# The last 20 ring tiles of a row-sum matrix product, converted one by one in a loop on ScalarE

## The chip, the cores and the metric

The kernel runs on one core of one Trainium2 chip. The metric is device microseconds of one execution. The median of three runs of the kernel before is 146.16 us.

## The reference

```python
def _L0_rec_ref(entity_idxs, W):                      # (1024, 12500) of zeros and ones, (128, 12500), float32
    entities = jnp.einsum('be,le->bl', entity_idxs, W)
    s = jnp.sum(entity_idxs, axis=1)
    s_safe = jnp.where(s != 0, s, 1.0)
    scale = jnp.where(s != 0, 1.0 / s_safe, 1.0)
    return entities * scale[:, None]                  # (1024, 128)
```

So the 12,500 columns are contracted, and every row of the result is divided by the sum of its row of `entity_idxs`.

## The kernel before, in words

The contraction dimension is cut into tiles of 128 (and a short one of 84). A tile holds 1024 values of x per partition (all rows of the batch) and 128 values of W, in float32. SyncE's queue brings 88 such tiles in 17 transfers ("pieces": twelve of 6 tiles, then 4, 4, 4, 2, 2) into `xw`, a ring of 24 tiles; then four tiles of x alone (88 to 91, one transfer each), and last `x_final`, the x of five more tiles, in eight transfers that are ordered by bank, that is by block of 128 batch rows (`FINAL`). The W of tiles 88 to 91 and of the last five comes early, in `w_last`.

Each tile passes three engines:

- ScalarE copies x from `xw` to `x_ring` in the format that TensorE multiplies (L243, L253). `x_ring` has room for four tiles.
- VectorE splits W into a high part and a rest (`parts`, L312 and L314) and makes a check of the x words that works beside the product (L319). It always works on a unit of two tiles.
- TensorE does 8 matmuls for a tile, one for each bank (L430), into eight banks of `acc`. A column of ones in `parts` gives the row sums.

GpSimd waits for each transfer and adds its tiles to the counter `tiles_in` (L196), on which ScalarE and VectorE wait. ScalarE and VectorE also wait for `products_done`, which TensorE raises after each unit of two tiles, so that they don't overwrite one of the four places of `x_ring` or `parts` that is still read: unit u waits for unit u-2. TensorE waits for each single tile, by `in_ring(t)`, on `parts_ready` and `x_ready`.

On ScalarE tiles 0 to 83 are converted in units of two by a hardware loop (`act.Fori`, L247: one instruction of 2048 elements for each unit), and tiles 84 to 91 by eight instructions of 1024 elements that are written out (L250 to L253). Then ScalarE converts `x_final` bank by bank (`CONVERTED`, L257), and TensorE does its last 40 matmuls with them. VectorE adds up the banks as they become full (L362), takes the inverse of the row sums (L371), and GpSimd, ScalarE and VectorE scale the results (L201, L267, L407), which are stored in four transfers.

Of the kernel before, what the change touches and what calls it, by code (L numbers as in the profile page):

```python
# [12 lines left out]
ACT = mybir.ActivationFunctionType  # L13
# [9 lines left out]
UNIT = 2  # L23
SLOTS = 2
DEEP = SLOTS * UNIT
RING = 24
PIECE = 6
MAIN = 3 * RING
TAIL = (4, 4, 4, 2, 2)
PIECES = (PIECE,) * (MAIN // PIECE) + TAIL  # L30
LOOP = MAIN + sum(TAIL)
X_ONLY = DEEP
# [32 lines left out]
def rec_kernel(nc, loop, ends, out, E):  # L65
    B, L = out.shape
# [12 lines left out]
    def edge(k):  # L79
        at, rows, cols = table[k]  # L80
        return ends[at:at + rows * cols].rearrange("(p f) -> p f", p=rows)

    def piece(k):

        at = FIRST_TILE[k] * P * ROW
        return loop[at:at + PIECES[k] * P * ROW].rearrange("(p j f) -> p j f", p=P, j=PIECES[k])
# [3 lines left out]
    with ExitStack() as ctx:  # L90
        def sb(name, shape, dt):
            return ctx.enter_context(nc.sbuf_tensor(name, shape, dt))

        def sem(name):
            return ctx.enter_context(nc.semaphore(name))

        xw = sb("xw", [P, RING, ROW], F32)
# [3 lines left out]
        x_ring = sb("x_ring", [P, DEEP, B], F32R)  # L101
# [13 lines left out]
        def low(words):  # L115

            return words.bitcast(U16).rearrange("p j (f h) -> p j f h", h=2)[:, :, :, LOW]

        def tiles(words, n):
            return words.rearrange("p (j f) -> p j f", j=n)  # L120
# [10 lines left out]
        tiles_in = sem("tiles_in")  # L131
# [5 lines left out]
        x_ready = sem("x_ready")  # L137
        parts_last_ready = sem("parts_last_ready")
        x_last_ready = sem("x_last_ready")
        products_done = sem("products_done")  # L140
# [24 lines left out]
        def used(u):  # L165

            return u + 3
# [8 lines left out]
        def slot(s):  # L176
            return s % SLOTS * UNIT

        def last_words(c):

            (b, _, j, _), (_, b1, _, j1) = FINAL[CHECKED[c][0]], FINAL[CHECKED[c][1] - 1]
            words = x_final.rearrange("p b j f -> p (b j f)")
            return words[:, (b * LAST + j) * P:((b1 - 1) * LAST + j1) * P]

        @block.gpsimd
        def _(pool):
            nc.gpsimd.memset(parts[:, :, L:PART].bitcast(F32), 1.0)
            nc.gpsimd.memset(parts[:, :, N - 1:N].bitcast(F32), 0.0)
            nc.gpsimd.memset(parts_last[:, :, L:PART].bitcast(F32), 1.0)
            nc.gpsimd.memset(parts_last[:, :, N - 1:N].bitcast(F32), 0.0)  # L190
            nc.gpsimd.memset(one[:, :], 1.0)
            nc.gpsimd.memset(low_max[:, :], 0.0).then_inc(ones_set, 1)

            for k, n in enumerate(PIECES + (1,) * X_ONLY):
                pool.wait_ge(piece_in[k], 16)
                pool.sem_inc(tiles_in, n)  # L196
            for d, (b0, b1) in enumerate(DONE[:POOL_DONE]):
                pool.wait_ge(inverse_done, d + 1)
                pool.wait_ge(y_summed, d + 1)
                for b in range(b0, b1):  # L200
                    nc.gpsimd.tensor_scalar(y[:, b, :], y_sum[:, b, 0:L], row_sum[:, b, 1:2], None,  # L201
                                            ALU.mult).then_inc(y_ready, 1)
# [30 lines left out]
        @block.scalar  # L233
        def _(act):
            act.wait_ge(short_in, 16)
            nc.scalar.activation(x_ring[0:short, SHORT_SLOT, :], xw_short[0:short, 0, 0:B],  # L236
                                 ACT.Copy).then_inc(x_ready, 1)

            def unit(i, s):
                u = SLOTS * i + s  # L240
                act.wait_ge(tiles_in, UNIT * u + UNIT)
                act.wait_ge(products_done, used(u - SLOTS))
                nc.scalar.activation(x_ring[:, slot(s):slot(s) + UNIT, :],  # L243
                                     xw[:, bass.ds(DEEP * i % RING + slot(s), UNIT), 0:B],
                                     ACT.Copy).then_inc(x_ready, UNIT)

            with act.Fori(0, LOOP // DEEP - 1) as i:  # L247
                for s in range(SLOTS):
                    unit(i, s)
            for t in range(LOOP - DEEP, LOOP + X_ONLY):  # L250
                act.wait_ge(tiles_in, t + 1)
                act.wait_ge(products_done, used((t - DEEP) // UNIT))
                nc.scalar.activation(x_ring[:, t % DEEP, :], xw[:, t % RING, 0:B], ACT.Copy).then_inc(x_ready, 1)  # L253

            for k, b, j0, j1 in CONVERTED:
                act.wait_ge(final_in[k], 16)
                nc.scalar.activation(x_last[:, b, j0:j1, :], x_final[:, b, j0:j1, :],  # L257
                                     ACT.Copy).then_inc(x_last_ready, 1)

            words = last_words(NC - 1)  # L260
            nc.scalar.activation(act_out[:, 0:words.shape[1]], low(tiles(words, 1))[:, 0, :], ACT.Copy,
                                 accum_out=low_max[:, UNITS + NC:1 + UNITS + NC]).then_inc(act_checked, 1)

            for d, (b, _) in enumerate(DONE[POOL_DONE:-1], POOL_DONE):
                act.wait_ge(inverse_done, d + 1)
                act.wait_ge(y_summed, d + 1)
                nc.scalar.activation(y[:, b, :], y_sum[:, b, 0:L], ACT.Copy,  # L267
                                     scale=row_sum[:, b, 1:2]).then_inc(y_act_ready, 1)
            b0, b1 = STORES[-1]
            act.wait_ge(y_ready, DONE[POOL_DONE - 1][1])  # L270
            act.wait_ge(y_act_ready, len(DONE) - 1 - POOL_DONE)
            act.dma_start(out_pairs[:, b0:b1, :], y[:, b0:b1, :]).then_inc(y_out, 16)

            act.wait_ge(path_known, 1)
            with act.If(act.value_load(inexact[0:1, 0:1], min_val=0, max_val=MOST) != 0):
                def load_w(first, n, source, rows=P):
                    act.dma_start(w_full[0:rows, first:first + n, 0:L], source).then_inc(full_w_in, 16)

                load_w(WHOLE, 1, tiles(edge(0)[:, B:], 1), rows=short)
                load_w(LOOP, W_LAST, tiles(edge(1), W_LAST))  # L280
                for k, n in enumerate(PIECES):
                    load_w(FIRST_TILE[k], n, piece(k)[:, :, B:ROW])

                def load_x(t, source):

                    act.wait_ge(full_used, t + 1)
                    act.dma_start(tiles(x_full, BANKS), source).then_inc(full_x_in, 16)

                t = 0
                for n, same in groupby(PIECES):  # L290
                    count = len(list(same))
                    rows = loop[t * P * ROW:(t + count * n) * P * ROW].rearrange(
                        "(k p j b f) -> k j p b f", k=count, p=P, j=n, f=P)
                    with act.Fori(0, count) as k:
                        with act.Fori(0, n) as j:
                            load_x(n * k + j + t, rows[k, j, :, 0:BANKS, :])
                    t += count * n
                with act.Fori(0, X_ONLY) as k:
                    load_x(k + t, x_only.rearrange("k p (b f) -> k p b f", f=P)[k])
                t += X_ONLY  # L300
                with act.Fori(0, LAST) as j:
                    load_x(j + t, x_final[:, :, j, :])
                act.wait_ge(y_out, 16 * (1 + len(STORES)))
                act.wait_ge(full_ready, 1)
                act.dma_start(out_pairs, y[:, :, :]).then_inc(full_out, 16)
                act.wait_ge(full_out, 16)
# [121 lines left out]
        def _(pe):  # L428
# [23 lines left out]
            for ready, (k, b, j0, j1) in enumerate(CONVERTED):  # L452
                pe.wait_ge(x_last_ready, ready + 1)
                for j in range(j0, j1):
                    mm = product(b, x_last[:, b, j, :], parts_last[:, j, :], last=j == LAST - 1)
                if j1 == LAST and any(b + 1 == end for _, end in DONE):
                    mm.then_inc(bank_full, 1)
# [66 lines left out]
```

## Time and profile before

| | |
|---|---|
| runs of the kernel | 146.26, 145.98, 146.16 us; median 146.16 |
| the profiled execution's own time | 146.63 us |
| its span in the trace | 144.8 us |
| busy: PE, VectorE, ScalarE, GpSimd | 105.2, 94.6, 96.4, 3.8 us |
| moved by DMA | 58.14 MB, mean 402 GB/s |
| mean granted clock of TensorE | 0.988 of full speed |

The page of the profile gives busy times of the engines over the span, the chain of work that ended last, and groups of instructions by line. The span is what the trace covers; the execution's own time is 1.83 us longer. Times in the views below are in microseconds from the start of the span.

### The profile page before, as it was taken

The page shows a single profiled execution, that of the slowest core. Times are in us where ns is not written, and L with a number is a line of the kernel's source. Part 1 is how long each engine was busy: PE and PEld are TensorE (multiplying, and loading weights), DVE is VectorE, ACT ScalarE, POOL GpSimd, SP SyncE. Part 2 cuts the span into 40 slices and gives each one's busy share as a digit, 9 for nine tenths or more (in the row PEclk, how much of TensorE's full clock was granted, in tenths as well). Part 3 has the DMA queues.
Part 4 walks back from the last instruction along what each step waited for, and adds up shares of the span by engine and source line. Part 5 has one row for each costly group of instructions (what it writes and reads, how often), then busy time and mean ns, then how long its engine had stood idle before and what let it go on. Part 6 is the DMA issues. An engine that isn't in the chain of part 4 may idle for free.

```text
span 144.8 us, 2768 instructions
## 1 busy us (share of the span) xinstructions
PE 105.2 (73%) x785; PEld 100.2 (69%) x785; DVE 94.6 (65%) x222; ACT 96.4 (67%) x66; POOL 3.8 (3%) x15
## 2 busy tenths in 40 slices
PE   0410299987959595976999595886959988799980
PEld 0400299977858485966988495976848987799970
DVE  0300968857495774847595684848588885799693
ACT  3202718868495775847595784848598885899972
POOL 1000000000000000000000000000000000000071
PEclk9999999999999999997899999999999999999999
DMA  6999898989899999999998989898999999999913
GB/s 214 374 458 430 374 489 367 489 382 474 382 474 397 458 420 435 458 397 458 397 474 382 481 382 481 382 474 382 446 428 428 407 453 392 411 413 403 363 43 111
DMA packets 4996, 58.14 MB, mean 402 GB/s; under 512 B 558, under 2 KB 1326, under 8 KB 2818
## 3 DMA queue, kind: packets, MB, share of 16 engines
q1 hardware_dynamic: 4850, 57.93, 94.9%
q10 hardware_dynamic: 144, 0.20, 0.4%
q14 instruction: 2, 0.02, 0.0%
HBM read 57.60 MB, written 0.52 MB: 401 GB/s over the span
## 4 chain that ended last, share of the span: by engine, by line
DMA 63%; PE 18%; DVE 6%; ACT 5%; issue 4%; DVEq 1%; SPq 1%; ACTq 0%; POOLq 0%
DMA xw<-loop 54%; PE acc L430 18%; DMA w_last<-ends 9%; ACT x_ring L243 5%; DVE y_sum L362 2%; DVE dve_out L319 1%; DVE parts L312 1%; DVE parts L314 1%; DVE parts_last L312 1%; DVE row_sum L386 0%; SPq L206 0%; DVEq L312 0%; DVEq L332 0%; DVE row_sum L371 0%; SPq L213 0%
## 5 line engine op out<-in xcount | busy, mean ns | idle before, releaser
L430 PE MATMUL acc<-parts,x_ring 128*128 128x258 f32 (+1 forms) x744 | 100.2, 293 | 35.3 <-ACT x_ring L243 20.1
L430 PEld LDWEIGHTS acc<-parts,x_ring 128*128 128x128 f32 (+1 forms) x744 | 95.3, 198 | 40.1 <-issue 24.6
L243 ACT ACTIVATE x_ring<-xw 128x2048 fp32r x42 | 79.2, 1911 | 40.6 <-POOLq L196 27.3
L319 DVE SCALAR_TENSOR_TENSOR dve_out<-xw 128x1024 bf16 (+1 forms) x46 | 56.0, 1218 | 0.0
L312 DVE CAST parts<-xw 128x256 fp32r x44 | 12.9, 294 | 28.3 <-POOLq L196 18.9
L314 DVE TENSOR_TENSOR parts<-xw,parts 128x256 fp32r<-128x256 f32 x44 | 18.7, 426 | 4.6
L253 ACT ACTIVATE x_ring<-xw 128x1024 fp32r<-128x1024 f32 x8 | 7.7, 1051 | 0.6 <-PE acc L430 0.6
L201 POOL TENSOR_SCALAR y<-y_sum,row_sum 128x128 f32<-128x128 f32 x5 | 3.3, 668 | 137.3 <-DVE row_sum L371 137.2
L312 DVE CAST parts_last<-w_last 128x640 fp32r<-128x640 f32 x1 | 0.8, 820 | 9.0 <-DMA w_last<-ends 9.0
L257 ACT ACTIVATE x_last<-x_final 128x640 fp32r<-128x640 f32 (+2 forms) x10 | 5.6, 624 | 0.1
L430 PE MATMUL acc<-parts_last,x_last 128*128 128x258 f32 x40 | 5.0, 284 | 0.0
L430 PEld LDWEIGHTS acc<-parts_last,x_last 128*128 128x128 f32 x40 | 4.9, 190 | 0.0
L319 DVE DVE_READ_ACCUMULATOR dve_out<-xw (+1 forms) x46 | 3.8, 82 | 0.0
L362 DVE TENSOR_REDUCE y_sum<-acc 128x129 f32<-128x258 f32 (+1 forms) x6 | 3.1, 509 | 0.8 <-PE acc L430 0.8
L319 DVE SCALAR_TENSOR_TENSOR dve_out<-x_final 128x320 bf16<-128x320 uint16 (+1 forms) x6 | 3.3, 544 | 0.3 <-DMA x_final<-ends 0.3
L312 DVE CAST parts<-xw_short 84x128 fp32r<-84x128 f32 x1 | 0.2, 224 | 4.6 <-DMA xw_short<-ends 4.6
L236 ACT ACTIVATE x_ring<-xw_short 84x1024 fp32r<-84x1024 f32 x1 | 1.1, 1057 | 2.6 <-DMA xw_short<-ends 2.6
L236 ACT ACT_TABLE_LOAD x1 | 1.3, 1283 | 0.7 <-PEq L515 0.7
L267 ACT ACTIVATE y<-y_sum,row_sum 128x128 f32<-128x128 f32 x2 | 0.8, 402 | 1.0 <-DVE row_sum L371 0.9
L314 DVE TENSOR_TENSOR parts<-w_last,parts 128x256 fp32r<-128x256 f32 x2 | 0.9, 426 | 0.2
L371 DVE RECIPROCAL row_sum<-row_sum 128x1 f32<-128x1 f32 (+1 forms) x6 | 0.9, 156 | 0.0
L314 DVE TENSOR_TENSOR parts_last<-w_last,parts_last 128x640 fp32r<-128x640 f32 x1 | 0.8, 826 | 0.0
(23 smaller groups left out, 6.0 us busy)
## 6 DMA issues: line engine op xcount, KB each, us to landing
xw<-loop SPq DMA_DIRECT2D x12, 3456.0 KB, 26.1
xw<-loop SPq DMA_DIRECT2D x3, 2304.0 KB, 25.9
xw<-loop SPq DMA_DIRECT2D x2, 1152.0 KB, 25.6
xw<-loop SPq DMA_DIRECT2D x4, 512.0 KB, 24.7
x_final<-ends SPq DMA_DIRECT2D x5, 320.0 KB, 17.8
x_final<-ends SPq DMA_DIRECT2D x1, 640.0 KB, 25.6
w_last<-ends SPq DMA_DIRECT2D x1, 576.0 KB, 13.0
xw_short<-ends SPq DMA_DIRECT2D x1, 378.0 KB
```

The lines of the kernel that those rows point to most:

```text
L201: nc.gpsimd.tensor_scalar(y[:, b, :], y_sum[:, b, 0:L], row_sum[:, b, 1:2], None, ALU.mult).then_inc(y_ready, 1)
L236: nc.scalar.activation(x_ring[0:short, SHORT_SLOT, :], xw_short[0:short, 0, 0:B], ACT.Copy).then_inc(x_ready, 1)
L243: nc.scalar.activation(x_ring[:, slot(s):slot(s) + UNIT, :], xw[:, bass.ds(DEEP * i % RING + slot(s), UNIT), 0:B], ACT.Copy).then_inc(x_re ...
L253: nc.scalar.activation(x_ring[:, t % DEEP, :], xw[:, t % RING, 0:B], ACT.Copy).then_inc(x_ready, 1)
L257: nc.scalar.activation(x_last[:, b, j0:j1, :], x_final[:, b, j0:j1, :], ACT.Copy).then_inc(x_last_ready, 1)
L267: nc.scalar.activation(y[:, b, :], y_sum[:, b, 0:L], ACT.Copy, scale=row_sum[:, b, 1:2]).then_inc(y_act_ready, 1)
L312: nc.vector.tensor_copy(parts[0:rows, :, 0:L], words).then_inc(high_done, 1)
L314: return nc.vector.tensor_tensor(parts[0:rows, :, PART:N - 1], words, parts[0:rows, :, 0:L].bitcast(F32), ALU.subtract)
L319: return nc.vector.scalar_tensor_tensor(tiles(dve_out[0:rows, buf, 0:n * f // 2], n), low(words[:, :, 0:f // 2]), 0.0, low(words[:, :, f / ...
L362: nc.vector.tensor_reduce(y_sum[:, b0:b1, :], acc[:, b0:b1, 0:N].rearrange("p b (k l) -> p b l k", k=2), AX.X, ALU.add).then_inc(y_summed, 1)
L371: return nc.vector.reciprocal(row_sum[:, b0:b1, 1], row_sum[:, b0:b1, 0])
L430: return nc.tensor.matmul(acc[:, b, 0:N], x, parts, start=first, stop=last)
```

## The change

ScalarE's loop over units of two tiles now ends after 18 rounds (tile 71, where the pieces of 6 tiles end). Tiles 72 to 91 are converted one by one, by a second hardware loop of 5 rounds with four tiles in each. Before, only tiles 84 to 91 were converted one by one, and those instructions were written out. So six instructions of 2048 elements become twelve of 1024, and eight written-out ones move into a loop, whose counts and addresses come from registers. The wait for `products_done` stands at every second tile instead of at each. No other engine's code and no transfer differs.

```diff
-            with act.Fori(0, LOOP // DEEP - 1) as i:
+            with act.Fori(0, MAIN // DEEP) as i:
                 for s in range(SLOTS):
                     unit(i, s)
-            for t in range(LOOP - DEEP, LOOP + X_ONLY):
-                act.wait_ge(tiles_in, t + 1)
-                act.wait_ge(products_done, used((t - DEEP) // UNIT))
-                nc.scalar.activation(x_ring[:, t % DEEP, :], xw[:, t % RING, 0:B], ACT.Copy).then_inc(x_ready, 1)
+            with act.Fori(0, (LOOP + X_ONLY - MAIN) // DEEP) as i:
+                for j in range(DEEP):
+                    t = DEEP * i + j + MAIN
+                    act.wait_ge(tiles_in, t + 1)
+                    if j % UNIT == 0:
+                        act.wait_ge(products_done, used(SLOTS * i + (j + MAIN) // UNIT - SLOTS))
+                    at = DEEP * i + j
+                    nc.scalar.activation(x_ring[:, j:j + 1, :], xw[:, bass.ds(at, 1), 0:B], ACT.Copy).then_inc(x_ready, 1)
```

The kernel before, ScalarE, at the end of its loop over units (`128x2048` is a unit of two tiles, `128x1024` one tile):

```order
L243 ACTIVATE x_ring<-xw 128x2048
L247 REGISTER_ALU
L247 COMPARE_AND_BRANCH
L253 ACTIVATE x_ring<-xw 128x1024 [waits products_done,tiles_in] x8
L257 ACTIVATE x_last<-x_final 128x640 [waits final_in_0] x2
```

The changed kernel, ScalarE, at the same place: the second loop begins, and its body's first two tiles and half of the third stand here (the lines are those of the changed kernel):

```order
L250 UNCONDITIONAL_BRANCH
L250 ISA
L255 ISA [waits tiles_in]
L257 ISA [waits products_done]
L257 ACTIVATE x_ring<-xw 128x1024
L253 REGISTER_ALU
L257 ISA [waits tiles_in]
L257 ACTIVATE x_ring<-xw 128x1024
L253 REGISTER_ALU
L255 REGISTER_ALU [waits tiles_in]
L257 ISA [waits products_done]
```

Between two conversions there now stand two or three register instructions that carry the waits, where before there was only the wait. The changed kernel, ScalarE, at the end of that loop's body:

```order
L257 ACTIVATE x_ring<-xw 128x1024
L253 REGISTER_ALU
L257 ISA [waits tiles_in]
L257 ACTIVATE x_ring<-xw 128x1024
L250 REGISTER_ALU
L250 COMPARE_AND_BRANCH
L261 ACTIVATE x_last<-x_final 128x640 [waits final_in_0] x2
```

After the fourth tile of a round stand one register instruction and the branch back; after the fifth round the conversions of `x_final` follow, as they did.

## Rows read from the trace of the kernel before

**Rows 1.** The page: busy times, and the chain that ended last by engine.

```profile
PE 105.2 (73%) x785; PEld 100.2 (69%) x785; DVE 94.6 (65%) x222; ACT 96.4 (67%) x66; POOL 3.8 (3%) x15
DMA 63%; PE 18%; DVE 6%; ACT 5%; issue 4%; DVEq 1%; SPq 1%; ACTq 0%; POOLq 0%
```

**Rows 2.** The chain that ended last in order of time: start, us, what.

```profile
95.15 26.34 DMA xw<-loop
121.51 0.03 POOLq L196
...
123.69 0.14 issue
123.82 12.93 PE acc L430 x106
136.78 0.71 DVE y_sum L362
```

**Rows 3.** Timeline of ScalarE from 116 us: start, us, engine, instructions [idle before <-releaser].

```profile
116.27 3.94 ACT L243 ACTIVATE x_ring<-xw 128x2048 fp32r x2 [0.41 <-POOLq L196]
121.77 3.73 ACT L243 ACTIVATE x_ring<-xw 128x2048 fp32r x2 [1.55 <-POOLq L196]
126.07 7.74 ACT L253 ACTIVATE x_ring<-xw 128x1024 fp32r<-128x1024 f32 x8 [0.58 <-PE acc L430]
133.79 0.74 ACT L257 ACTIVATE x_last<-x_final 128x640 fp32r<-128x640 f32 x1
133.79 1.37 ACT L257 ACTIVATE x_last<-x_final 128x640 fp32r<-128x640 f32 x2
...
139.40 0.72 ACT L261 ACTIVATE act_out<-x_final 128x640 bf16<-128x640 uint16 x1
141.10 0.93 ACT L267 ACTIVATE y<-y_sum,row_sum 128x128 f32<-128x128 f32 x2 [0.89 <-DVE row_sum L371]
```

**Rows 4.** Timeline of TensorE from 123 us.

```profile
123.82 11.70 PE L430 MATMUL acc<-parts,x_ring 128*128 128x258 f32 x96 [1.34 <-ACT x_ring L243]
135.36 0.88 PE L430 MATMUL acc<-parts_last,x_last 128*128 128x258 f32 x6
```

**Rows 5.** Landings: GpSimd's L196 in two stretches, and issues of `x_final` from 108.12.

```profile
L196 POOLq EVENT_SEMAPHORE  x1: 17/17/17, 127.1 to 127.1; - x1
L196 POOLq EVENT_SEMAPHORE  x1: 17/17/17, 132.2 to 132.2; - x1
...
108.12 20.05 SPq L222 DMA_DIRECT2D x_final<-ends  x8
x_final<-ends SPq DMA_DIRECT2D x1, 640.0 KB, 25.6
```

**Rows 6.** Timeline of VectorE, from 124 us to its last bank.

```profile
124.10 0.42 DVE L314 TENSOR_TENSOR parts<-xw,parts 128x256 fp32r<-128x256 f32 x1
...
135.45 0.49 DVE L319 SCALAR_TENSOR_TENSOR dve_out<-x_final 128x320 bf16<-128x320 uint16 x1 [0.33 <-DMA x_final<-ends]
...
136.78 0.70 DVE L362 TENSOR_REDUCE y_sum<-acc 128x258 f32<-128x516 f32 x1 [0.83 <-PE acc L430]
...
141.51 0.21 DVE L386 TENSOR_SCALAR row_sum<-acc 128x1 f32<-128x1 f32 x1
```

**Rows 7.** The page's groups of conversions: busy, mean ns of one, idle before.

```profile
L243 ACT ACTIVATE x_ring<-xw 128x2048 fp32r x42 | 79.2, 1911 | 40.6 <-POOLq L196 27.3
L253 ACT ACTIVATE x_ring<-xw 128x1024 fp32r<-128x1024 f32 x8 | 7.7, 1051 | 0.6 <-PE acc L430 0.6
```

**Rows 8.** Two stretches: length, busy PE, PEld, DVE, ACT, POOL, granted clock, DMA share, GB/s.

```profile
64.50:66.60 2.10, 0.34 (x3) 0.37 (x4) 1.89 (x6) 2.10 (x2) 0.00 (x0) 1.00 1.10 474
66.60:70.05 3.45, 3.45 (x19) 3.45 (x18) 1.62 (x4) 1.47 (x2) 0.00 (x0) 0.51 1.04 449
```

**Rows 9.** Timeline from 138 us: the scaling on GpSimd and the last store.

```profile
138.26 3.36 POOL L201 TENSOR_SCALAR y<-y_sum,row_sum 128x128 f32<-128x128 f32 x5 [137.24 <-DVE row_sum L371]
...
142.47 0.33 SPq L229 DMA_DIRECT2D out<-y  x1
```

## The prediction, made before the changed kernel had run

> **What bounds the kernel now.** I read the page first. No engine is busy for more than 73% of the span, and the chain that ended last is 63% transfers [rows 1]: for most of the time the kernel waits for data. A change on ScalarE that leaves transfers alone can then only pay where the chain is not a transfer, so I read the chain in order of time next [rows 2]. Its last transfer, the piece of tiles 80 to 83, ends at 121.49 (95.15 + 26.34), and GpSimd passes it on at 121.51. From there on the chain is: ScalarE converts tiles 80 and 81 in one instruction, 0.14 us pass, TensorE starts at 123.82 and runs without a break for 12.93 us, and at 136.78 VectorE takes the first full banks. So from 121.5 us on the work is bound not by transfers but by TensorE, which begins 2.3 us after its data have landed. The timelines of the engines then say what each waits for: ScalarE idled 1.55 us for the piece [rows 3], TensorE 1.34 us for ScalarE [rows 4], VectorE 0.83 us for TensorE at 136.78 [rows 6]. That last 0.83 us is the most that an earlier TensorE can give, if VectorE stays as it is.
>
> **Before tile 80.** Tiles 72 to 79 are now eight single conversions instead of four double ones. One takes 1.05 us and a double one 1.91 us [rows 7], but what counts is the pitch, from start to start. Eight singles follow each other in 7.74 us, so the pitch is (7.74 - 1.05) / 7 = 0.956 us; two doubles take 3.73 us [rows 3], so their pitch is 3.73 - 1.91 = 1.82 us. The change costs 2 x 0.956 - 1.82 = 0.09 us for each pair, 0.4 us over these four. It is hidden: ScalarE idles 1.55 us before tile 80, waiting for its landing. If that cover were gone, these 0.4 us would be lost. Nothing of the transfers moves: the ring's places that the late transfers reuse held tiles of at most 67 (92 - 1 - 24), which the old loop still converts.
>
> **Tile 80, the term that counts.** ScalarE starts it when it started the double one, 121.77, 0.26 us after GpSimd's signal. That latency already includes register instructions like those of the new loop, and I keep it. The single conversion ends at 121.77 + 1.05 = 122.82, and with the same 0.14 us TensorE starts at 122.96 instead of 123.82: 0.86 us earlier. VectorE's parts of tiles 80 and 81 are no hindrance, since TensorE's wait at 123.82 was ended by ScalarE; those of tiles 82 and 83 are ready at 124.10 + 0.42 = 124.52 [rows 6], and TensorE now wants them at 122.96 + 2 x 0.96 = 124.88.
>
> **Tiles 81 to 91.** TensorE's 96 matmuls take 11.70 us, the last of them 0.28, so the pitch is 0.120 us, or 0.96 us for a tile [rows 4]. ScalarE's is 0.956. They run side by side at the same pace, and neither gains on the other. Three things could hold ScalarE up:
>
> - the room in `x_ring`. Tile 84 may start when 80 and 81 are multiplied, about 122.96 + 1.92 + 0.3 = 125.2; ScalarE comes to it at 121.77 + 4 x 0.956 = 125.6. The 0.58 us for which it waited there [rows 3] vanish.
> - landings. Tile 86 is passed on at 127.1 [rows 5] and can start at 127.4; ScalarE comes at 127.5. Tile 91 is passed on at 132.2 and can start at 132.46; ScalarE would come at 121.77 + 11 x 0.956 = 132.3. So the last tile is 0.16 us late: TensorE starts it at 132.46 + 1.05 + 0.14 = 133.65 and has done it by 134.61. That lateness costs little, since the next term decides.
> - register work. The new body has two or three register instructions between conversions, and a branch after each fourth. I cost them at nothing, because the old loop has three between its two conversions too, and the second one still starts before the first has ended (3.73 us for two of 1.91 each). They run under the conversion ahead of them. If they didn't, see the second rival.
>
> Here a rule of the Trainium skill speaks against the change. The rows say that a double costs 1.82 us of pitch and two singles 1.91. The Trainium skill (Perfetto Trace Analysis, Optimizing Scalar/DVE Operations) says that an instruction of ScalarE on SBUF carries some 93 ns of fixed overhead and that grouping into larger operations pays where the engine is saturated. By that figure the six extra instructions would cost 6 x 0.093 = 0.56 us, an estimate from that page; by the rows it is 6 x 0.09 = 0.54 us, so the trace agrees with the price. But only the last two of the six split pairs (tiles 80 to 83) lie behind the wait at 121.77, and there the removed wait of 0.58 us more than pays for them.
>
> **The last banks.** The first part of `x_final` lands at 108.12 + 25.6 = 133.72 [rows 5]. ScalarE is free at about 133.5 and starts it where it did, at 133.79. So from here ScalarE has no earlier work to do, and TensorE gets its data for banks 0 and 1 at 133.79 + 0.74 + 0.14 = 134.67 and 133.79 + 1.37 + 0.14 = 135.30. Five matmuls take 0.60 us, so bank 1's last one starts at 135.30 + 0.48 = 135.78. Before, it was the tenth from 135.36, thus at 136.44, and VectorE took over at 136.78, 0.34 us later. Now VectorE starts at 135.78 + 0.34 = 136.12. Its own work before that ends at 135.94 (135.45 + 0.49), so it is ready. **The gain at this point is 136.78 - 136.12 = 0.66 us**; 0.20 of the 0.86 us are lost to the landing of `x_final`.
>
> **From there to the end** nothing gives it back, as I read it. VectorE works without a break from 136.78 to its last bank at 141.51 [rows 6]. Shifted by 0.66 it comes to the last bank at 140.85; ScalarE's last conversion ends near 139.5 as before, and TensorE needs 0.14 us, two matmuls of 0.12 and the 0.34 us, thus 140.2 at the latest. ScalarE's L267 wants to start at 141.10 - 0.66 = 140.44, and what stands ahead of it ends at 139.40 + 0.72 + 0.19 for reading the sum, about 140.2. GpSimd's five scalings begin when VectorE's inverse is done [rows 9] and move too, and the last store goes out at 141.81 instead of 142.47.
>
> **Sum.** 0 before tile 80, -0.86 at tile 80, +0.20 at `x_final`, 0 behind it: -0.66 us. The span becomes 144.8 - 0.66 = 144.1 us and the profiled execution, with the same 1.83 us around it, 145.97. That execution lay 0.47 us above the median of the runs (146.16), from which I subtract the same: **145.5 us**.
>
> **Rivals.** What this kernel's measurement can tell from no change is about 0.2%, 0.29 us.
>
> *No change.* The earlier start is eaten tile by tile. Either TensorE, which now gets each tile just in time, loses a little at each: 0.07 us at each of 12 tiles would be 0.84 us. Or conversions in the new loop lose their overlap, so that the pitch is 1.05 us: then ScalarE is free at 121.77 + 12 x 1.05 = 134.4, bank 1 is converted at 135.8, and VectorE starts at 135.8 + 0.14 + 0.48 + 0.34 = 136.7, where it did. For it: both engines' paces are within 0.004 us of each other, so any loss shows in full. Against it: the old loop overlapped. 146.0 to 146.3 us.
>
> *Slower, by register work in the open.* One mechanism: the register instructions and waits of a tile run only after the conversion before it. The pitch lies between 0.956 (all hidden) and 1.05 + 0.26 = 1.31 us (all of the latency from signal to start in the open). It decides from where 12 pitches + 1.37 + 0.14 + 0.48 + 0.34 from 121.77 reach 136.78, a pitch of 1.06. At 1.31 VectorE starts at 139.8, 3.0 us later: 149.2 us. The only thing that speaks for it is that a single gives half as much cover as a double; against it speak the 3.73 us. I take the low end.
>
> *Slower, by the clock.* At 66.6 us, just as TensorE came back from a wait in which it had been busy for 0.34 of 2.10 us, its granted clock was 0.51 for 3.45 us, the lower of its two levels, 1.2 GHz instead of 2.4 [rows 8]. The new loop changes the breaks between tiles 74 and 80 and keeps one of over 1 us before tile 80. If such a spell fell behind tile 80, TensorE would do 3.45 us of work at half the rate, lose 1.7 us and be 1.0 us late in the sum: 147.2 us. Against it: one such spell in the whole trace between many breaks of that length, and none in the tail.
>
> *More.* If `x_final` lands a little earlier than here, the gain goes up to the 0.83 us of VectorE's wait: 145.3 us. That is the forecast's own lower edge.
>
> **Numbers.** The forecast has 0.68, within 145.25 to 145.85. No change has 0.17, the two slower cases 0.07 and 0.06, and the rest 0.02 is spread over these. The range of 8 in 10 takes in the forecast and most of the no-change case: 145.2 to 146.4. Faster by over 0.2%: 0.70; within 0.2%: 0.17; slower: 0.13.
>
> **What the changed profile would show.** ScalarE's single conversions 0.95 to 0.96 us apart from about 121.8 on, without the wait of 0.58 us for TensorE; if they are 1.05 or more apart, the overlap step is wrong. TensorE back at work at about 122.96; its last ring product at 134.6; a first matmul of `x_last` at about 134.7, not 135.36. VectorE's first L362 at about 136.1, and the idle time before it down from 0.83 to some 0.2. If TensorE is early and L362 isn't, the step on the last banks is wrong. The transfers, and the piece that ends at 121.5 above all, should be where they were.

## The result, and the profile after

The changed kernel has a median of 145.30 us (145.16 to 145.33, 6 runs), the kernel before, beside it, 145.95 us (145.85 to 146.26, 6 runs). The ratio is 0.9948, with a 95% interval of 0.9936 to 0.9961: faster by 0.5%. The profiled execution took 145.31 us, its span is 143.5 us. In a second comparison, on another occasion (the last of the experiments), the ratio was 0.9955 (0.9939 to 0.9971), medians 145.36 and 145.98.

The span of the trace is 1.3 us shorter than that of before, twice what the runs gained. The chain in order of time says why (start, us, what; lines from here on are those of the changed kernel, L434 is its matmul, L366 its bank sum):

```profile
94.49 26.29 DMA xw<-loop
120.81 0.03 POOLq L196
...
121.03 1.07 ACT x_ring L257
122.10 0.14 issue
122.24 13.19 PE acc L434 x106
135.45 0.71 DVE y_sum L366
```

Beside [rows 2] two things moved. The piece of tiles 80 to 83 is passed on at 120.81 instead of 121.51, 0.70 us earlier, though no transfer was changed. GpSimd's first piece already shows it, here in the trace after and, below it, in the trace of before:

```profile
L196 POOLq EVENT_SEMAPHORE  x1: 17/17/17, 12.6 to 12.6; - x1
```
```profile
L196 POOLq EVENT_SEMAPHORE  x1: 17/17/17, 13.3 to 13.3; - x1
```

So most of this part, some 0.65 us, is a difference in when the first transfer lands, and it is there from the start; the first experiment asks whether it belongs to the kernel. The rest is the change's own: measured from the passing on of that piece, VectorE's first bank sum starts after 135.45 - 120.81 = 14.64 us instead of 136.78 - 121.51 = 15.27 us. That is **0.63 us**, and I call this distance the *tail lag* below, since it leaves the start out.

ScalarE's timeline beside [rows 3]:

```profile
115.53 3.91 ACT L257 ACTIVATE x_ring<-xw 128x1024 fp32r x4 [0.25 <-POOLq L196]
121.03 11.68 ACT L257 ACTIVATE x_ring<-xw 128x1024 fp32r x12 [1.59 <-POOLq L196]
133.09 5.71 ACT L261 ACTIVATE x_last<-x_final 128x640 fp32r<-128x640 f32 x10 [0.38 <-DMA x_final<-ends]
138.71 0.72 ACT L265 ACTIVATE act_out<-x_final 128x640 bf16<-128x640 uint16 x1
139.77 0.93 ACT L271 ACTIVATE y<-y_sum,row_sum 128x128 f32<-128x128 f32 x2 [0.25 <-DVE row_sum L375]
```

Tiles 80 to 91 are now one row: twelve conversions in 11.68 us, without the wait of 0.58 us for TensorE that stood before tile 84, at a pitch of at most (11.68 - 1.06) / 11 = 0.965 us, the late tile 91 included. What ends ScalarE's idle time before `x_final` is a transfer now, for 0.38 us: it has become faster than the data. TensorE and VectorE beside [rows 4] and [rows 6]:

```profile
122.24 11.81 PE L434 MATMUL acc<-parts,x_ring 128*128 128x258 f32 x96 [1.43 <-ACT x_ring L257]
133.98 5.45 PE L434 MATMUL acc<-parts_last,x_last 128*128 128x258 f32 x40
```
```profile
134.75 0.49 DVE L323 SCALAR_TENSOR_TENSOR dve_out<-x_final 128x320 bf16<-128x320 uint16 x1 [0.33 <-DMA x_final<-ends]
135.45 0.69 DVE L366 TENSOR_REDUCE y_sum<-acc 128x258 f32<-128x516 f32 x1 [0.20 <-PE acc L434]
```

The 96 matmuls take 11.81 us, as good as the 11.70 us of before, now that each tile is waited for. The 40 last ones, which start behind the same conversions of `x_final` as before, take 5.45 us instead of some 5.0; I read this as waiting for those conversions. VectorE's idle time ahead of its first bank sum is down from 0.83 to 0.20 us. What used to be TensorE's lateness is nearly used up. The last store, beside [rows 9], went out at:

```profile
141.14 0.33 SPq L229 DMA_DIRECT2D out<-y  x1
```

### The profile page after: what moved, and what is told of

Read it like the earlier page. It is cut to its first block, busy times and chain, and to the rows that moved or that the text cites. A ratio compares the mean times of both kernels' runs of the same rounds, so it can differ in the third digit from the quotient of the medians.

```text
span 143.5 us, 2803 instructions
## 1 busy us (share of the span) xinstructions
PE 104.8 (73%) x785; PEld 99.7 (69%) x785; DVE 94.5 (66%) x222; ACT 96.8 (67%) x72; POOL 3.8 (3%) x15
## 4 chain that ended last, share of the span: by engine, by line
DMA 63%; PE 18%; DVE 6%; ACT 5%; issue 4%; DVEq 1%; SPq 1%; ACTq 0%; POOLq 0%
DMA xw<-loop 55%; PE acc L434 18%; DMA w_last<-ends 9%; ACT x_ring L243 4%; DVE y_sum L366 2%; DVE dve_out L323 1%; DVE parts L316 1%; ACT x_ring L257 1%; DVE parts L318 1%; DVE parts_last L316 1%; DVE row_sum L390 0%; SPq L206 0%; DVEq L316 0%; DVEq L336 0%; DVE row_sum L375 0%
## 5 line engine op out<-in xcount | busy, mean ns | idle before, releaser
L434 PE MATMUL acc<-parts,x_ring 128*128 128x258 f32 (+1 forms) x744 | 99.2, 292 | 34.9 <-ACT x_ring L243 19.0
L434 PEld LDWEIGHTS acc<-parts,x_ring 128*128 128x128 f32 (+1 forms) x744 | 94.5, 197 | 39.3 <-issue 22.9
L243 ACT ACTIVATE x_ring<-xw 128x2048 fp32r x36 | 67.8, 1911 | 37.4 <-POOLq L196 25.2
L257 ACT ACTIVATE x_ring<-xw 128x1024 fp32r x20 | 19.5, 1047 | 2.4 <-POOLq L196 1.8
L434 PE MATMUL acc<-parts_last,x_last 128*128 128x258 f32 x40 | 5.4, 292 | 0.0
L434 PEld LDWEIGHTS acc<-parts_last,x_last 128*128 128x128 f32 x40 | 5.1, 189 | 0.3
L366 DVE TENSOR_REDUCE y_sum<-acc 128x129 f32<-128x258 f32 (+1 forms) x6 | 3.0, 508 | 0.2 <-PE acc L434 0.2
```

The source lines that it names most:

```text
L243: nc.scalar.activation(x_ring[:, slot(s):slot(s) + UNIT, :], xw[:, bass.ds(DEEP * i % RING + slot(s), UNIT), 0:B], ACT.Copy).then_inc(x_re ...
L257: nc.scalar.activation(x_ring[:, j:j + 1, :], xw[:, bass.ds(at, 1), 0:B], ACT.Copy).then_inc(x_ready, 1)
L366: nc.vector.tensor_reduce(y_sum[:, b0:b1, :], acc[:, b0:b1, 0:N].rearrange("p b (k l) -> p b l k", k=2), AX.X, ALU.add).then_inc(y_summed, 1)
L434: return nc.tensor.matmul(acc[:, b, 0:N], x, parts, start=first, stop=last)
```

## The experiments

My theory: the gain is one thing, TensorE's earlier start behind the landing of tiles 80 to 83, carried to the end by single conversions of all four tiles, and cut off by the landing of `x_final`. Rivals: the loop gains or costs something by itself; the split of tiles 72 to 79 has a share; the pace of the engines, not the landing, cuts it off. Each kernel ran beside the kernel before. The tail lag is read from one trace of each. For e8 and e9 it has no entry, since there tiles 80 and 81 come in a transfer of their own.

| run | median us (runs) | before (runs) | ratio, 95% interval | tail lag |
|---|---|---|---|---|
| e0_before_again | 146.03 (12) | 145.99 (35) | 1.0009, 0.9998 to 1.0019 | 15.35 |
| e1_loop_only | 145.93 (11) | 145.99 (35) | 0.9995, 0.9985 to 1.0006 | 15.27 |
| e4_split_80_83 | 145.33 (12) | 145.99 (35) | 0.9968, 0.9946 to 0.9991 | 14.64 |
| e3_split_80_81 | 145.85 (11) | 145.99 (35) | 0.9987, 0.9978 to 0.9996 | 15.13 |
| e6_before_short91 | 146.03 (12) | 145.95 (29) | 0.9999, 0.9977 to 1.0021 | 15.35 |
| e7_after_short91 | 145.03 (6) | 145.95 (29) | 0.9931, 0.9906 to 0.9956 | 14.38 |
| e2_split_72_79 | 146.50 (12) | 145.95 (29) | 1.0024, 0.9993 to 1.0056 | 16.61 |
| e5_all20_written | 145.41 (12) | 145.95 (29) | 0.9964, 0.9941 to 0.9987 | 14.67 |
| e9_before_finer | 145.36 (12) | 145.98 (35) | 0.9956, 0.9929 to 0.9984 | - |
| e8_after_finer | 145.39 (12) | 145.98 (35) | 0.9961, 0.9940 to 0.9983 | - |
| e10_all_single | 145.27 (12) | 145.98 (35) | 0.9950, 0.9935 to 0.9965 | 14.65 |
| e11_after_again | 145.36 (12) | 145.98 (35) | 0.9955, 0.9939 to 0.9971 | 14.63 |

**The kernel before once more** (no edit).

> The kernel before, unchanged, timed against itself. It tells what the comparison can resolve, and whether the 0.65 us by which the first piece landed later in the trace of before (13.25 us, against 12.60 us in the trace of the change) belongs to the kernel or to the single execution. If it belongs to the execution: a ratio within 0.2% of 1, and a first landing anywhere from 12.6 to 13.3 us. If it belongs to the kernel: 13.2 to 13.3 us again. In both cases VectorE's first bank sum (L362) starts 15.3 us after the piece of tiles 80 to 83 is passed on.

Ratio 1.0009, and its first piece is passed on at 12.7 us, not 13.3. The start belongs to the single execution; e5, below, had 13.2 us again. So of the 1.33 us by which the end of the trace moved, some 0.65 us are the start and 0.63 the change. The tail lag of 15.35 instead of 15.27 us says how well that measure repeats: differences of 0.1 us in it mean nothing.

**The loop alone** (the same tiles 84 to 91, with the change's loop body).

```diff
-            for t in range(LOOP - DEEP, LOOP + X_ONLY):
...
+            FROM = LOOP - DEEP
+            with act.Fori(0, (LOOP + X_ONLY - FROM) // DEEP) as i:
...
```

> Only the second half of the change: the eight single conversions of tiles 84 to 91, which were written out before, stand in a loop of two rounds with four tiles each. No pair is split. My theory (the gain is the early start of tile 80): no change, within 0.2%, first bank sum 15.3 us after the piece of tiles 80 to 83 is passed on. Rival (the loop itself gains, by its fewer waits): part of the 0.65 us. Rival (the loop costs, and the split pays for it): slower by some 0.1 us or more.

Ratio 0.9995, tail lag 15.27. The second half of the change is worth nothing and costs nothing. Its row for the eight tiles of [rows 3]:

```profile
125.50 7.75 ACT L258 ACTIVATE x_ring<-xw 128x1024 fp32r x8 [0.62 <-PE acc L435]
```

7.75 us in a loop against 7.74 written out: the register instructions and the branch cost nothing that shows, so they run under the conversions.

**Only tiles 80 to 83 split**, in the loop of before up to tile 79 and written out from there.

```diff
-            with act.Fori(0, LOOP // DEEP - 1) as i:
+            with act.Fori(0, 20) as i:
...
-            for t in range(LOOP - DEEP, LOOP + X_ONLY):
...
+            t = DEEP * 20
+            while t < LOOP + X_ONLY:
+                n = UNIT if t in () else 1
+                act.wait_ge(tiles_in, t + n)
+                act.wait_ge(products_done, used((t - DEEP) // UNIT))
+                nc.scalar.activation(x_ring[:, t % DEEP:t % DEEP + n, :], xw[:, t % RING:t % RING + n, 0:B],
+                                     ACT.Copy).then_inc(x_ready, n)
+                t += n
```

> Only the two pairs behind the piece of tiles 80 to 83 are split; tiles 0 to 79 stay in pairs in the loop, tiles 80 to 91 are written out one by one. My theory: the whole gain of the change, 0.65 us, first bank sum 14.6 us after that piece is passed on. Rival (the split of tiles 72 to 79 has a share): less than the change gains.

Medians 0.66 us apart, tail lag 14.64 us, as with the change. So two of the six split pairs carry all of it. The mean ratio, 0.9968, is drawn up by two runs (146.23 and 146.64); the interval holds the change's. Its chain (columns as above) had a surprise:

```profile
120.75 0.03 POOLq L196
...
121.46 0.44 DVE parts L318
121.90 0.10 issue
122.00 11.89 PE acc L434 x96
133.91 1.45 PE acc L434 x10
135.39 0.71 DVE y_sum L366
```

Written out, tile 80's conversion starts at 120.79, 0.04 us after the signal, where register instructions made it 0.22. TensorE is then released by VectorE's `parts` at 121.90, no longer by ScalarE. It starts 1.25 us after the signal instead of 1.43, and still the bank sum comes after the same 14.64 us: these 0.18 us are lost to `x_final` too. TensorE's own wait ahead of tile 80 is down to 0.16 us here, because with pairs it finishes tile 79 only after the piece has landed; in this kernel a still earlier tile 80 would find it nearly busy.

**Only tiles 80 and 81 split** (against e4: 82 and 83 in one again).

```diff
-                n = UNIT if t in () else 1
+                n = UNIT if t in (82,) else 1
```

> Only the pair 80 and 81 is split; tiles 82 and 83 are converted together again, tiles 84 to 91 one by one as before, all written out. TensorE gets tile 80 at +1.2 us after the piece is passed on, 0.86 us earlier than before, but tile 82 only when the pair is done: 0.26 + 1.91 + 1.91 + 0.14 = 4.2 us after, as before. My theory (the single conversions must go on until ScalarE's lead is carried to the end): TensorE waits about 0.85 us before tile 82 and the gain is lost, within 0.2% of before. Rival (the early start alone counts, as VectorE or the ring was the limit behind it): the whole 0.65 us, or a good part of it.

TensorE's rows:

```profile
122.12 2.13 PE L434 MATMUL acc<-parts,x_ring 128*128 128x258 f32 x16 [0.25 <-DVE parts L318]
124.87 9.86 PE L434 MATMUL acc<-parts,x_ring 128*128 128x258 f32 x80 [0.62 <-ACT x_ring L255]
```

TensorE begins early, at 122.12, and then waits 0.62 us for the pair 82 and 83 (0.85 expected). The tail lag is 15.13 us, 0.14 less than before. That fits the shorter start of a written-out wait, and there is a trace of it in the runs too (0.9987, interval below 1 by a hair). Beyond this the early start alone is worth nothing; an instruction of two tiles right behind it takes the lead back.

**The landing of `x_final`: a shorter load of tile 91, with the old loops and with the new.**

```diff
-                sp.dma_start(xw[:, (LOOP + k) % RING, 0:B], x_only[k]).then_inc(piece_in[len(PIECES) + k], 16)
+                part = P if k == X_ONLY - 1 else B
+                sp.dma_start(xw[:, (LOOP + k) % RING, 0:part], x_only[k][:, 0:part]).then_inc(piece_in[len(PIECES) + k], 16)
```

> The kernel before, with one part left out: of tile 91 only the x of the first bank is loaded (64 KB instead of 512), the other banks' x of that tile is whatever the ring holds. All that lands behind it lands some 1.1 us earlier against the piece of tiles 80 to 83; what the engines compute keeps its length. My theory: TensorE is the bound there anyway, so the first bank sum stays at 15.3 us behind that piece, and the time stays within 0.3% of before. Rival (the landing of x_final already bounds the kernel before): faster by up to 1.1 us.

> The same shorter load of tile 91 in the changed kernel (one part of the work left out, as in the run beside it). My theory: of the 0.86 us by which TensorE gets tile 80 earlier, 0.2 us are lost to the landing of tile 91 and of x_final; with both landing 1.1 us earlier, the first bank sum starts at 14.4 us behind the piece of tiles 80 to 83 instead of 14.6, and the kernel is faster than the one with the same load and the old loops by 0.85 us instead of 0.65. Rival (the lead is lost in ScalarE's or TensorE's own pace): 14.6 us as without it.

Both kernels leave out most of tile 91's x; they serve only to move the landings. `x_final` landed 1.04 us earlier against the piece of tiles 80 to 83 in both. VectorE's first bank sum with the old loops and, below it, with the new:

```profile
136.30 0.69 DVE L363 TENSOR_REDUCE y_sum<-acc 128x258 f32<-128x516 f32 x1 [1.49 <-PE acc L431]
```
```profile
135.22 0.70 DVE L367 TENSOR_REDUCE y_sum<-acc 128x258 f32<-128x516 f32 x1 [0.99 <-PE acc L435]
```

With the old loops nothing came of it (146.03 beside 145.95, tail lag 15.35): VectorE only waited longer for TensorE, 1.49 us. TensorE was the bound, as [rows 2] said. With the new loops the tail lag fell from 14.64 to 14.38 us, and the medians of the two are 1.00 us apart instead of 0.65. So the landings of tile 91 and `x_final` are what cut the gain off: the 0.2 us of the sum, which came back when they moved. The two moved together, and no run tells their shares apart. I had expected 0.85 us between the two, not 1.00. The traces have 0.97 us: 0.89 by TensorE's start, and 0.07 because its 96 matmuls took 11.70 us in e7 and 11.77 in e6, a difference that the kernel before shows against itself too (11.70, and 11.77 in e0).

**Only tiles 72 to 79 split**, 80 to 83 in pairs (against e4).

```diff
-            with act.Fori(0, 20) as i:
+            with act.Fori(0, 18) as i:
...
-            t = DEEP * 20
+            t = DEEP * 18
...
-                n = UNIT if t in () else 1
+                n = UNIT if t in (80, 82) else 1
```

> The rest of the split alone: tiles 72 to 79 one by one, 80 to 83 in pairs again, 84 to 91 one by one, all written out. My theory: TensorE's work on these tiles moves earlier, but it then waits for the piece of tiles 80 to 83 all the same, so no more than the 0.1 to 0.2 us that the written-out wait saves after that piece is passed on: within 0.2% of before, first bank sum 15.1 to 15.3 us behind that piece. Rival (the split of tiles 72 to 79 has a share of the gain): 14.9 us or less.

This missed: 146.50 us. Of the twelve runs six lie at 145.49 to 145.91 us, about where I had expected them, five at 147.09 to 147.23 and one at 148.69, which the ratio in the table leaves out. The profiled one is of the second kind (147.09), and the stretches of its trace show what that is (columns as [rows 8]):

```profile
120.85:122.80 1.95, 0.00 (x0) 0.00 (x0) 1.68 (x3) 1.95 (x2) 0.00 (x0) 1.00 1.02 425
122.80:126.40 3.60, 3.56 (x17) 3.59 (x18) 1.96 (x6) 1.71 (x1) 0.00 (x0) 0.53 1.00 413
126.40:136.00 9.60, 9.60 (x82) 9.60 (x82) 8.77 (x22) 9.38 (x11) 0.00 (x0) 1.00 1.03 404
```

It is the clock rival, in another kernel than the one I had feared it for. TensorE was done early with tile 79 and got tile 80 late, as a pair; when it came back its granted clock was 0.53 for 3.6 us, 1.2 GHz for nearly all of it, and 17 matmuls were done where 30 would have been. Its row shows the pause ahead:

```profile
122.84 13.21 PE L434 MATMUL acc<-parts,x_ring 128*128 128x258 f32 x96 [2.16 <-ACT x_ring L255]
```

2.16 us, where the change has 1.43 and the kernel before 1.34 at this place. The 96 matmuls took 13.21 us instead of 11.70, and the tail lag is 16.61 us, 1.34 more than before. Only one execution has a trace, but the mean granted clocks of the others agree: 0.969 to 0.981 in the five of 147 us, 0.982 to 0.995 in the six below 146. That the longer pause is the cause wasn't tested by itself. In the 18 timed runs of the changed kernel none was above 145.78; but single runs that are 1 us or so too long, with no trace to explain them, occur with shorter pauses as well (one of twelve in e4, e5, e6, e8 and e9, and up to 147.66 in the kernel before). On the question e2 was built for: the half of the runs without the fall leaves no more than 0.2 us to tiles 72 to 79, and with e4, which needs none of them, they have no share in the gain.

**All 20 tiles written out** (against e4).

```diff
-            with act.Fori(0, 20) as i:
+            with act.Fori(0, 18) as i:
...
-            t = DEEP * 20
+            t = DEEP * 18
```

> All 20 tiles one by one as in the change, but written out, so without the register instructions and the branch. My theory (they run under the conversion ahead): the same 0.65 us as the change, first bank sum at 14.6 us; tile 80 starts 0.05 us after the signal instead of 0.23, which gains nothing, since x_final decides. Rival (the register work costs something at each tile): faster than the change by 0.1 us or more.

Tail lag 14.67 us, median 0.54 us below before: no better than the loop.

**Finer pieces, with the old loops and with the new.**

```diff
-TAIL = (4, 4, 4, 2, 2)
+TAIL = (4, 4, 2, 2, 2, 2)
```

> The kernel before with the pieces of the ring's end cut as 4, 4, 2, 2, 2, 2 tiles instead of 4, 4, 4, 2, 2: tiles 80 and 81 land about 2.75 us before 82 and 83. My theory (the gain is TensorE's earlier start behind that landing, bounded by x_final's landing): the finer pieces give by themselves what the change gives, 0.65 us, with the conversions in pairs as before. Rival (the size of the conversion matters in its own right): no change, or half of it.

> Both together: the changed kernel with the finer pieces. My theory: the two don't add up, since both are bounded by the landing of x_final: 0.65 to 0.8 us faster than the kernel before, VectorE's idle time before its first bank sum stays above 0.1 us. Rival (they are two gains): 1.2 us or more.

145.36 and 145.39 us: each is as good as the change, and both together are no better. With the finer pieces and pairs TensorE's tiles 74 to 91 stand in one row, without the pause of 1.34 us that the kernel before has ahead of tile 80, and still VectorE's first bank sum has the 0.2 us ahead of it that it has with the change:

```profile
115.28 18.71 PE L430 MATMUL acc<-parts,x_ring 128*128 128x258 f32 x144 [0.29 <-ACT x_ring L243]
133.13 1.37 ACT L257 ACTIVATE x_last<-x_final 128x640 fp32r<-128x640 f32 x2 [0.48 <-DMA x_final<-ends]
135.49 0.70 DVE L362 TENSOR_REDUCE y_sum<-acc 128x258 f32<-128x516 f32 x1 [0.21 <-PE acc L430]
```

**All 92 tiles one by one** (against the kernel before; one loop with the change's body for every tile).

```diff
-            with act.Fori(0, LOOP // DEEP - 1) as i:
...
+            with act.Fori(0, (LOOP + X_ONLY) // DEEP) as i:
+                for j in range(DEEP):
+                    act.wait_ge(tiles_in, DEEP * i + (j + 1))
...
```

> All 92 tiles one by one in a loop, also the 72 that the change leaves in pairs. ScalarE has some 0.09 us more work for each pair, 3.2 us over 36 pairs. My theory: the transfers bound that stretch and ScalarE idles at each piece, so this is the same as the change, 0.65 us faster than before. Rival (fixed cost of an instruction counts on a busy engine): up to 3 us slower than the change. Rival (earlier products free the ring earlier): still faster.

145.27 us, 0.9950 (0.9935 to 0.9965), the same as the change, and that with 36 more pairs split. The group's row of the page:

```profile
L252 ACT ACTIVATE x_ring<-xw 128x1024 fp32r x92 | 89.5, 1047 | 37.6 <-POOLq L196 30.6
```

ScalarE still idles for 30.6 us behind GpSimd's signals, that is for data. The Trainium skill (Perfetto Trace Analysis, Optimizing Scalar/DVE Operations) ties its advice to group to a saturated engine, and names the other side itself: where ScalarE isn't saturated but leaves gaps on others, smaller instructions may let work be done sooner. The trace of before has that second case at tile 80, with 1.34 us of gap on TensorE; in the 36 pairs more that e10 splits ScalarE isn't saturated either, and what holds everything up is the transfers, so there the size makes no difference.

**The change once more** (no edit).

> The changed kernel, unchanged, beside the three others on the same chip. My sum gave 0.66 us; the comparison on record has a ratio of 0.9948, which is 0.76 us of 146, by six runs of each. If the sum is right and the rest was scatter: 0.60 to 0.70 us between the medians, 14.64 us from the passing on of tiles 80 to 83 to the first bank sum. If something of the change gains more than I saw: 0.75 us or more again.

0.9955, medians 0.62 us apart, tail lag 14.63 us.

## Why the prediction was right and where it was wrong

*Before tile 80*: right. The split there is hidden behind the 1.59 us that ScalarE waits for the piece, and e2 and e4 give it no share. That the piece itself would end at 121.5 again was wrong for this trace, by the 0.7 us of its earlier start; the times that the prediction gives come out when they are counted from there (TensorE back at 122.96, 1.45 us after the signal, measured 1.43).

*Tile 80*: 0.86 us forecast. TensorE started 2.31 us after the signal before and 1.43 us after it now, so 0.88.

*Tiles 81 to 91*: as forecast. There is no wait for room, the twelve conversions keep a pitch of 0.965 us or less, and the register work is hidden (e1, e5).

*The last banks*: 0.66 us forecast, 0.63 in the traces. The cut by the landing of `x_final` was argued then and is shown now by e6 and e7.

*To the end*: nothing was given back. The tail lag and the end of the trace moved by the same amount: the last store (L229) went out 1.33 us earlier in the span, the 0.70 and the 0.63.

*The rivals.* The no-change rival (a loss at each tile, or conversions 1.05 us apart) is refuted by the change's own rows: 96 matmuls in 11.81 us instead of 11.70, and a pitch of 0.965 us. The register rival is refuted by the same pitch, and by e1 and e5. The clock rival is real, in another kernel. That its 147.2 us agree with the 147.09 to 147.23 of five runs of e2 is in part luck: the forecast was a loss of 1.7 us less the gain of 0.66, on a base of 146.16, while e2 has no such gain and its 96 matmuls lost 1.5 us on a base of 145.95. The rival of more gain put its limit at VectorE's wait of 0.83 us. With `x_final` earlier the gain was 1.00 us, because that wait grows when the landing moves (1.49 us in e6).

*The sum and the range*: this is the step that failed, if narrowly. The gain, -0.66 us, was right; the base it was subtracted from was too high, and the low end of the range was too near. The base was 146.16 us, the median of three runs; with more runs the kernel before has 145.95 to 145.99, and from 145.95 the same sum gives 145.29, where 145.30 was measured. So the low end, 145.2, which was set 0.3 us below the forecast, lay only 0.1 us below what the sum gives from the right base. The ratio of the first comparison, 0.9948 or 0.76 us, puts the changed kernel at 145.19 beside 145.95, just outside. The mis-sized term is the base, by 0.2 us. I had given the gain bounds and the base none, though its three runs differed by 0.28 us. From 145.95 the prediction's own largest gain of 0.83 us would have set the low end at 145.1. The profiled execution of before could have warned me: its 146.63 us contain the late first landing, and without those 0.65 us they are 145.98, an estimate from one trace that agrees with the later runs. The 0.10 us by which that ratio exceeds the sum is inside its interval (0.57 to 0.93 us) and didn't come back (0.66 us by the ratio of e11); it stays scatter as far as these runs tell.

## What to carry to other kernels

Where the chain leaves the transfers and enters a pipeline of engines, the first instruction behind the last late landing can be worth up to its whole length beyond one tile (here 0.86 us, of which the next landing left 0.63): make it small, and keep the ones behind it small as well, since one large instruction takes the lead back (e3). Finer transfers at that place bought the same thing here, and the two didn't add up, because the next landing bounds both. And a base has an error as well as a gain: when a change is worth half a percent, give the range the scatter of the runs on top.

## What the runs showed of the hardware

- A conversion whose wait is carried by register instructions in a loop starts 0.22 us after the signal in the changed kernel (0.26 in the kernel before), a written-out one 0.04 to 0.05 us after it (e3, e4, e5; 0.10 in e2). Back to back there is no difference (7.75 and 7.74 us for eight).
- The first transfer lands at 12.5 to 12.7 us of the span in twelve of the fourteen traces and at 13.2 to 13.3 in the other two (before and e5), and the transfers behind it move along. Spans of single traces differ by 0.65 us for this alone.
- A fall of the granted clock to the lower level while the transfers are the bound costs nothing here; the same fall in the tail of e2 cost 1.34 us of tail lag. The trace of before had one at 66.6 us [rows 8], that of e1 had none at all until the matmuls were over, and that of e10 four before 103 us; tiles 80 to 83 were passed on 108.2 us after the first piece in all three.
